# A graph network on one core: accumulations closed by their last product, five adjacency units loaded during the batches, and the sums normalised in five blocks

## The diff under test

- A chunk's accumulation in PSUM ends with its last product; before, a product with zeros followed that closed the whole bank.
- A rank column is one comparison with a scalar on VectorE; before, it had a multiplication by ones too. VectorE makes 8 of a group's 17 columns, before 10, and ScalarE the rest.
- Five of the 30 adjacency units (four resident ones and one of the ring) are loaded before the last row is stored; the buffers of the batches were moved for it.
- The message sums are normalised by five blocks: four times in seven parts that stand between batches on VectorE, and the last block behind the batches. The high half is made by VectorE too, before by ScalarE.
- A memset of one row of 3200 elements goes from VectorE to GpSimd, and TensorE waits for it.

```diff
+CLOSES = {(n, max(u for u, (g, _, _) in enumerate(BATCHES[n][1]) if any(p[0] == c for p in window_pieces(g))), c)
+          for n, done in DONE_AT.items() for _, c in done}
...
+EARLY = (0, 1, 8, 9)
...
-BY_DVE = 10
+BY_DVE = 8
...
+        at[0] = 2 * UNIT
+        zeros_h = carve([CHUNK], F16)
+        msg16 = [carve([BT, 2 * C], F16) for _ in range(DEEP)]
+        assert at[0] <= 16 * TP
...
+        others = [k for k in range(n_res) if k not in EARLY]
         for c, q in units:
-            if q in RESIDENT:
-                resident_of[c, q] = len(resident_of)
+            if q == RESIDENT[0] and c < len(EARLY):
+                resident_of[c, q] = EARLY[c]
+            elif q in RESIDENT:
+                resident_of[c, q] = others.pop(0)
...
+                if a in (2 * UJ + 2, 2 * UJ + 4):
+
+                    for k in range(2):
+                        sp.wait_ge(line_stored[k], 32 * len(range(k, 2 * UJ, 2)))
+                    c = (a - 2 * UJ - 2) // 2
+                    sp.dma_start(res[EARLY[c]], unit_source(c, RESIDENT[0])).then_inc(res_loaded[EARLY[c]], 16)
+                if a == 4 * UJ + 1:
+                    for k in range(2):
+                        sp.wait_ge(line_stored[k], 32 * len(range(k, 4 * UJ, 2)))
+                    sp.dma_start(ring[2], unit_source(0, 3)).then_inc(streamed[2], 16)
+                if a == NJ - 2:
+                    sp.wait_ge(picks_ready, LAST_OF[NJ - 2] + 1)
+                    for c in (2, 3):
+                        sp.dma_start(res[EARLY[c]], unit_source(c, RESIDENT[0])).then_inc(res_loaded[EARLY[c]], 16)
...
+                    if i is None and ((c, q) == (0, 3) or (q == RESIDENT[0] and c < len(EARLY))):
+                        continue
                     if (c, q) in streamed_of:
                         v = streamed_of[c, q]
-                        sp.wait_ge(unit_used, i * (2 * STREAMED) + (r0 * STREAMED + v + 1))
+                        if i is None:
+                            sp.wait_ge(unit_used, v + 1)
+                        else:
+                            sp.wait_ge(unit_used, i * (2 * STREAMED) + (r0 * STREAMED + v + 1))
...
-            stream(0, 0)
+            stream(None, 0)
...
+            pool.wait_ge(iotas_ready, 5)
+            nc.gpsimd.memset(h0t[C:C + 1, :], 1.0).then_inc(w_folded, 1)
...
+                pool.wait_ge(streamed[2], 16)
+                land(nc.gpsimd.dma_start(ring[2], unit_source(0, 3)))
+                for c, k in enumerate(EARLY):
+                    pool.wait_ge(res_loaded[k], 16)
+                    land(nc.gpsimd.dma_start(res[k], unit_source(c, RESIDENT[0])))
+                settle()
...
-            act.wait_ge(h1_ready, 1)
-            nc.scalar.activation(hh[0][0][:, :, 0:C], norm_c, ACT.Copy, scale=H_UP).then_inc(hi_ready, 1)
...
-            nc.vector.memset(h0t[C:C + 1, :], 1.0)
...
-                    last = nc.vector.scalar_tensor_tensor(out=is_rank[g % 2][:, t, :], in0=iota_h, scalar=rank_x[g % 2][:, t:t + 1],
-                                                          in1=ones, op0=ALU.is_equal, op1=ALU.mult)
+                    last = nc.vector.tensor_scalar(is_rank[g % 2][:, t, :], iota_h, rank_x[g % 2][:, t:t + 1], None, ALU.is_equal)
...
+            def normalise(q, part):
+
+
+                own = slice(q * UJ, (q + 1) * UJ)
+                x, out, sq = z_acc[:, own, :], norm_c[:, own, :], norm_s[:, own, :]
+                mean, var, neg, rstd = (v[:, own] for v in stat)
+                wide = (lambda v: v.unsqueeze(2).to_broadcast([P, UJ, C]))
+                high = hh[0][0][:, own, :]
+                if part == 0:
+                    dve.wait_ge(sums_out, 2 * (q + 1) * UJ)
+                    dve.wait_ge(pq_stored, 48)
+                    link(nc.vector.tensor_reduce(out=mean, in_=x, axis=AX.X, op=ALU.add))
+                    link(nc.vector.tensor_scalar(neg, mean, -1.0 / C, None, ALU.mult))
+                    link(nc.vector.tensor_tensor(out, x, wide(neg), ALU.add))
+                if part == 1:
+                    link(nc.vector.tensor_tensor(sq, out, out, ALU.mult))
+                    link(nc.vector.tensor_reduce(out=var, in_=sq, axis=AX.X, op=ALU.add))
+                    link(nc.vector.tensor_scalar(neg, var, 1.0 / C, LN_EPS, ALU.mult, ALU.add))
+                if part == 2:
+                    rsqrt_begin(link, rstd, neg)
+                if part in (2, 3, 4):
+                    rsqrt_step(link, rstd, mean, neg)
+                if part == 5:
+                    link(nc.vector.tensor_tensor(sq, out, wide(rstd), ALU.mult))
+                    link(nc.vector.tensor_scalar(out, sq, 0.0, None, ALU.max))
+                    link(nc.vector.tensor_scalar(high[:, :, 0:C], out, H_UP, None, ALU.mult))
+                if part == 6:
+                    dve.wait_ge(mix_loaded, 16)
+                    nc.vector.scalar_tensor_tensor(out=x, in0=out, scalar=mix[:, 0:1], in1=x, op0=ALU.mult, op1=ALU.add)
+                    link(nc.vector.scalar_tensor_tensor(out=high[:, :, C:2 * C], in0=out, scalar=H_UP, in1=high[:, :, 0:C],
+                                                        op0=ALU.mult, op1=ALU.subtract))
+                    link(nc.vector.tensor_scalar(hh[0][1][:, own, :], high, A_HI, None, ALU.mult))
...
-            dve.wait_ge(sums_out, 2 * NJ)
-            link(layernorm_relu(z_acc[:], norm_c, norm_s))
-            dve.sem_inc(h1_ready, 1)
-            dve.wait_ge(mix_loaded, 16)
-            link(nc.vector.scalar_tensor_tensor(out=z_acc[:], in0=norm_c, scalar=mix[:, 0:1], in1=z_acc[:],
-                                                op0=ALU.mult, op1=ALU.add))
-            dve.wait_ge(hi_ready, 1)
-            link(nc.vector.scalar_tensor_tensor(out=hh[0][0][:, :, C:2 * C], in0=norm_c, scalar=H_UP,
-                                                in1=hh[0][0][:, :, 0:C], op0=ALU.mult, op1=ALU.subtract))
-            link(nc.vector.tensor_scalar(hh[0][1], hh[0][0], A_HI, None, ALU.mult))
+                for q in range(NQ - 1):
+                    if 0 <= n - 4 - LAST_OF[q * UJ + UJ - 1] < PARTS:
+                        normalise(q, n - 4 - LAST_OF[q * UJ + UJ - 1])
+
+            for part in range(PARTS):
+                normalise(NQ - 1, part)
...
-                dve.wait_ge(hi_ready, k + 2)
+                dve.wait_ge(hi_ready, k + 1)
...
-                                                    start=False, stop=False)
-                for _, c in DONE_AT.get(n, ()):
-                    whole = ps[CHUNK_BANK[c % 3]][:, :] if c < NC - 1 else ps[7][:, 0:LAST_AT + TOP]
-                    last = nc.tensor.matmul(whole, zeros_h[:, 0:P], zeros_h[:, 0:CHUNK if c < NC - 1 else LAST_AT + TOP],
-                                            start=False, stop=True)
+                                                    start=False, stop=(h == 1 and (n, u, c) in CLOSES))
...
+            pe.wait_ge(adjacency_final, 1)
```

More of the change, by code:

```diff
@@ L286, in gnn_kernel @@
         is_node = [carve([2, BT * P], F16) for _ in range(DEEP)]
-        zeros_h = carve([CHUNK], F16)
         edge_src = [carve([BT, P], F16) for _ in range(DEEP)]
@@ L291, in gnn_kernel @@
         msg = [carve([BT * C], F32) for _ in range(DEEP)]
-        msg16 = [carve([BT, 2 * C], F16) for _ in range(DEEP)]
         line16 = [carve([ROW // NJ], F16) for _ in range(2)]
+        assert at[0] <= ARENA - UNIT and stage_at + 2 * PLACES * P <= 8 * UNIT and 10 * UNIT <= stage_at + 4 * PLACES * P
         fold_h = sb("fold_h", [P, 2, C], F16)
@@ L331, in gnn_kernel @@
         line_stored = [sem(f"line_stored{k}") for k in range(2)]
-        h1_ready = sem("h1_ready")
         res_loaded = [sem(f"res_loaded{k}") for k in range(n_res)]
@@ L732, in link, with rsqrt_begin @@
                 dve.wait_ge(dve_step, done[0])
-            def rsqrt(did, y, t, v):
+            def rsqrt_begin(did, y, v):
                 yi = y.bitcast(I32)
@@ L738, in rsqrt, with rsqrt_step @@
                 did(nc.vector.tensor_scalar(yi, yi, -1.0, RSQRT_MAGIC, ALU.mult, ALU.add))
+            def rsqrt_step(did, y, t, v):
+                did(nc.vector.scalar_tensor_tensor(out=t, in0=y, scalar=-0.5, in1=v, op0=ALU.mult, op1=ALU.mult))
+                did(nc.vector.tensor_tensor(t, t, y, ALU.mult))
+                did(nc.vector.scalar_tensor_tensor(out=y, in0=t, scalar=1.5, in1=y, op0=ALU.add, op1=ALU.mult))
+            def rsqrt(did, y, t, v):
+                rsqrt_begin(did, y, v)
                 for _ in range(3):
-                    did(nc.vector.scalar_tensor_tensor(out=t, in0=y, scalar=-0.5, in1=v, op0=ALU.mult, op1=ALU.mult))
-                    did(nc.vector.tensor_tensor(t, t, y, ALU.mult))
-                    did(nc.vector.scalar_tensor_tensor(out=y, in0=t, scalar=1.5, in1=y, op0=ALU.add, op1=ALU.mult))
+                    rsqrt_step(did, y, t, v)
             def layernorm_relu(x, out, sq):
@@ L927, in chunk_low @@
```

(5 more changed lines are left out.)

## The computation

```python
h = relu(layernorm(x))
e = concat(h[src], h[dst] - h[src])             # per edge
m = silu(batchnorm(e @ W.T))
x = x + segment_sum(m, src)
H = X = relu(layernorm(x))
Z = w[0] * H
for l in range(1, 11):
    H = segment_sum(edge_weight * H[src], dst)
    n = norm(H, axis=1)
    H = H / (n + 1e-8) * tanh(n + 1e-8)
    Z = Z + w[l] * H
out = x + Z
```

## The kernel as it stood

| what | before |
|---|---|
| median of 3 runs | 1699.05 us (1698.56 to 1707.71) |
| the profiled execution: its time, its span | 1696.59 us, 1695.0 us |
| 160 to 250 us (slots): busy PE, DVE, ACT, POOL | 58.34, 90.00, 52.94, 41.85 us; granted clock 0.88 |
| 500 to 700 us (batches): busy PE, DVE, ACT, POOL | 194.41, 150.54, 127.05, 117.45 us; granted clock 1.00 |
| rank columns of VectorE, mean of one, 170 to 330 us | 486 ns |
| closing matmuls, count and mean of one, 500 to 900 us | 122, 357 ns (by the chain of waits 0.23 us each) |
| 1230 to 1300 us (layers): busy PE; DMA | 68.81 us; 337 GB/s, share 0.91 |
| DMA at about 965 us, two slices of 1.75 us | 211 and 234 GB/s, between 425 and 433 |

### One profiled run, no edit

The page is one execution under the profiler, slowest core; times in us unless marked ns, Lnnn a source line. Parts: engine busy times, 40 slices in busy tenths (PEclk is TensorE's granted clock), DMA queues, the critical chain, the costliest instruction groups (busy, mean ns, idle before and its releaser), DMA issues.

```text
span 1695.0 us, 47983 instructions
## 1 busy us (share of the span) xinstructions
PE 1459.1 (86%) x18794; PEld 1016.5 (60%) x18794; DVE 1132.5 (67%) x3247; ACT 648.4 (38%) x1678; POOL 470.4 (28%) x851
## 2 busy tenths in 40 slices
PE   3566666659999999999999588999999999999996
PEld 3455555549999889889999333444444444444442
DVE  7999999957777777777777534454553544544544
ACT  1455555536666666666666111111111111111111
POOL 0244444425565555555555100000000000000000
PEclk9789889979999999999999799999999999999998
DMA  2300000046555566555564699989989998898984
GB/s 52 78 14 3 4 4 3 4 159 236 214 212 210 199 231 237 218 205 204 205 236 156 249 425 422 352 332 350 341 321 351 338 347 329 340 347 333 355 328 165
DMA packets 84445, 385.95 MB, mean 228 GB/s; under 512 B 30651, under 2 KB 33930, under 8 KB 53258
## 3 DMA queue, kind: packets, MB, share of 16 engines
q1 hardware_dynamic: 84234, 383.15, 60.9%
HBM read 339.21 MB, written 43.91 MB: 226 GB/s over the span
## 4 chain that ended last, share of the span: by engine, by line
PE 67%; issue 10%; DMA 7%; POOL 7%; DVE 6%; ACT 1%; SPq 0%; POOLq 0%; DVEq 0%; ACTq 0%
PE bank L1229 34%; PE bank L1176 7%; DMA arena<-adjacency 6%; PE bank L1137 4%; POOL arena L465 4%; PE bank L1166 4%; PE bank L1138 3%; PE bank L1144 2%; PE bank L1146 2%; PE bank L1147 2%; PE bank L1145 2%; PE bank L1180 2%; PE bank L1174 2%; POOL arena L458 1%; POOL arena L468 1%
## 5 line engine op out<-in xcount | busy, mean ns | idle before, releaser
L1229 PE MATMUL bank<-arena,hh_all 128*128 128x512 f16 (+1 forms) x3500 | 685.3, 353 | 36.9 <-ACTq L685 20.0
L1229 PEld LDWEIGHTS bank<-arena,hh_all 128*128 128x128 f16 x3500 | 302.6, 98 | 391.4 <-DMA arena<-adjacency 29.6
L671 ACT ACTIVATE arena<-bank 128x512 f16<-128x512 f32 x325 | 191.2, 588 | 207.3 <-PE bank L1138 194.3
L1176 PE MATMUL bank<-arena 128*128 128x96 f16 (+15 forms) x2978 | 246.0, 200 | 1.0 <-issue 0.8
L965 DVE TENSOR_TENSOR arena<-bank,arena 128x384 f32<-128x384 f32 x325 | 177.4, 546 | 82.2 <-PE bank L1138 80.9
L1176 PEld LDWEIGHTS bank<-arena 128*128 128x128 f16 x2978 | 211.9, 97 | 18.3 <-issue 0.7
L586 POOL TENSOR_TENSOR arena<-arena 128x256 f16<-128x256 f32 x325 | 212.1, 652 | 25.9
L1166 PE MATMUL bank<-arena 128*128 128x128 f16 x1274 | 217.1, 218 | 0.9 <-POOL arena L586 0.9
L866 DVE SCALAR_TENSOR_TENSOR arena<-arena 128x128 f16<-128x128 f16 x480 | 204.1, 486 | 0.0
L1021 DVE TENSOR_REDUCE n_sq<-square 128x4 f32<-128x256 f32 (+1 forms) x70 | 27.3, 390 | 258.1 <-ACT square L705 256.6
L584 POOL CAST arena<-arena 128x256 f16<-128x256 f32 x325 | 127.8, 393 | 230.8 <-ACT arena L676 228.3
(11 more groups left out here) (182 smaller groups left out, 2438.4 us busy)
## 6 DMA issues: line engine op xcount, KB each, us to landing
arena<-adjacency SPq DMA_DIRECT2D x192, 1280.0 KB, 8.0
arena<-slot_rows SPq DMA_DIRECT2D x44, 1632.0 KB, 11.1
adjacency<-arena SPq DMA_DIRECT2D x25, 1536.0 KB, 5.9
arena<-slot_rows SPq DMA_DIRECT2D x4, 1600.0 KB, 9.3
arena<-slot_rows SPq DMA_DIRECT2D x2, 1664.0 KB, 9.6
slot_rows<-arena SPq DMA_DIRECT2D x74, 0.5 KB
arena<-q_halves SPq DMA_DIRECT2D x47, 24.0 KB
p_rows<-hh_all SPq DMA_DIRECT2D x1, 800.0 KB, 5.3
```

Source lines behind the costliest of these rows:

```text
L671: nc.scalar.activation(edge_src[n % DEEP][:, 0:nt, :], ps[0][:, 0:nt * P].rearrange("p (t b) -> p t b", b=P), ACT.Copy).then_inc(src_out, 1)
L1176: last = nc.tensor.matmul(bank, edges, edge_dst[n % DEEP][:, u, w0:w0 + wide, 1 - h], start=False, stop=False)
L1229: last = nc.tensor.matmul(ps[ACC[c]][:, 0:nd], hh[r0 % 2][part][:, j, :], a[:, part, :], start=(j == 0 and part == 0), stop=(j == NJ - 1 a ...
```

## Expected

It took VectorE, then TensorE, to bound the slots, TensorE (97% busy) the batches and loads the first layer. Slots, closings, first layer, setup and normalising summed as 1699 - 48 - 39 - 17 - 2 + 5 = 1598 us, range 1560 to 1640.

## Measured

The edit saved 3.0% of the run time.

The changed kernel takes 1649.71 us (1648.40 to 1653.66), before 1701.07 in the same comparison; the ratio is 0.970 with a 95% interval of 0.966 to 0.973.

What follows compares the result with a forecast made beforehand.

Steps and rivals of the forecast that it cites:

- Slots: Slot stage, 48 groups: with lighter rank columns VectorE stops setting the pace; 48 x 1.0 = 48 us less.
- the floor: Slot stage: TensorE's own work of 5.91 - 1.03 = 4.9 us a group becomes the bound once VectorE falls below it.
- Setup: Setup: the memset moved off VectorE saves 2 us.
- Closings: Batches: removing the closing matmuls gives 37 us, all on the path, counted as 39 with their gaps.
- Normalising between batches: Batches: 28 parts of about 1 us each on VectorE, which has some 25% idle; 5 us allowed as lost.
- First layer: First layer, waiting for loads: five of 30 units loaded early save 15.4 us, 17 with the pause before the first product.
- the shortened normalising gives no more, since the loads bind: End of the batches: shorter normalising adds nothing to the 17 us, because the first layer waits for loads.
- Layers: Rest of the layers: no term in the forecast's sum; the stage table gives its forecast as 0.
- The way to slower: Early loads and normalising hold back picks, 0.4 us in each of 325 batches, rank columns gain nothing: 1773 us; slower 0.02.

## Review

### Why the prediction was wrong

The main cause of the measured outcome: the slot stage gave 61 us (48 groups of 5.91 us became 48 of 4.64; with that part of the change undone the kernel took 1715.3 us), and the first layer 14. The other gains were taken back, mostly by the supply of TensorE's instructions, which cost 28 us more in the layers and 23.9 - 6.9 = 17 us more in the batches, and by 11 us of the normalising. So 51 us were left of the 101 forecast.

- **Slots, forecast 48 us less, measured 61.** That VectorE's columns set the pace was right; a column's median fell from 339 to 242 ns. What failed is the floor: TensorE's own work, taken as 4.9 us a group, was to become the bound. It was read from one group in which the granted clock was 0.71; in the group ahead, at 1.00, TensorE idled 2.71 of 5.92 us, which leaves 3.2. After the change the granted clock is 1.00 (its 2.4 GHz level), sixteen matmuls that took 2.86 us in the group that was read take 1.64, and TensorE idles 1.42 us of 4.64. VectorE remains the bound, so the 13 us over the forecast come from a misread term.
- **Setup, forecast 2 us less:** the first ranks are ready 3.6 us sooner (61.5 us, before 65.1); about right.
- **Closings, forecast 39 us less, all on the path.** The step from "TensorE is busy for 97% of the time" to "all on the path" failed. With the closings put back into the changed kernel the batches took 599.5 us, without them 582.2: 17.3 us. Most of the rest went into waits at the borders of TensorE's instruction blocks, 9.8 us with them and 23.9 without: with the closings in, the next block more often came in time. Another 4 went into waits at the opening zeros of the blocks of nodes (7.4 us with them, 11.2 without).
- **Normalising between batches, forecast 5 us lost, measured 11** (batches of 571.1 us with it all behind them). It was read as a share of VectorE's idle time; TensorE waited for the picks 15 times, 11.5 us in all, in the batches where seven parts follow one another.
- **First layer, forecast 17 us less, measured 14.** The loads bind, as forecast. The step "the shortened normalising gives no more, since the loads bind" failed: the loads go on only when the first products free the ring's buffers. With all normalising behind the batches the first product came 26 us later, and so, by 25 us, did the last wait for a load. So the 14 us rest on the shortened normalising as well; what it and the early loads give singly no run shows.
- **Layers, forecast no change, measured 28 us more.** This step wasn't written down at all: that the layers' code is untouched was taken to mean that their time is. The 350 matmul and weight-load instructions that went, less one wait, moved TensorE's loop by 349 instructions, so that it touches eight blocks of 256 instructions and no longer seven. It was loaded anew in each pass, with about 9 us lost at each of three jumps back. With 93 idle instructions ahead of the loop, which bring it back to seven blocks, the changed kernel took 1626.5 us and not 1649.7 (ratio to the kernel before 0.956, 0.954 to 0.959); with 163, which bring it to eight, the kernel before took 1728.4 and not 1701.1.
- **The way to slower,** early loads and normalising holding back the picks by 0.4 us a batch, came true only in small: 11 us from the normalising.

Left open: with the closings back the batches are 21 us slower than before, and 13 us of waits in the normalising batches and 3 at the borders explain 16 of them. The other 5 are busy time of TensorE (567.5 us, before 562.2, for the same matmuls), with no cause shown. The early loads' own share was not tried alone.

### What to carry to other kernels

A change that takes instructions away moves everything behind them: if a later loop's time changes without a reason, compare the packets on the instruction queue of the two pages, and shift the loop by idle instructions at a place where its engine waits anyway. An engine that is busy for 97% is the bound only until its next limit; the "issue" waits in its list of waits, which no other engine and no load ended, show how near the instruction supply is. Idle time of an engine is no store: four times seven parts of about 1 us, in an engine with a quarter of its time idle, still cost 11 us, as the results that TensorE waited for came late where seven parts follow one another.

### What the runs showed of the hardware

- **Instruction blocks.** TensorE's instructions come in packets of 16,384 bytes, 256 instructions. A loop of 1,635 that touches seven blocks is loaded once, the same loop touching eight is loaded anew in every pass: 9 packets, and at each jump back a stop of 3.6 to 5.3 us and a second of 1.2 to 1.8 (the five runs with eight blocks). In the changed kernel the two stops make 4.8 to 6.1 us of about 9 lost at a jump, and the granted clock is 0.82 or 0.83 in a slice of 20 us at each, which is part of the rest. The Trainium skill, "Runtime: NRT & Kernel Launch", section "Instruction fetch mechanics", states 16 KiB blocks and 128 KiB for TensorE, and that a taken branch whose target isn't in the current window of two pages forces a fetch. The packets' size and the stop at the jump agree. The window of two pages doesn't: here a jump back over seven blocks fetched nothing, and the measured limit lies between seven and eight. The page calls the cost of a block's border mostly hidden; in the batches it was 23.9 us of 582.
- **GpSimd holds up VectorE.** The shapes of one line, as the view of the rank column's line in the changed kernel gives them (min/median/max ns):

```profile
L912 DVE TENSOR_SCALAR arena<-arena x384: 235/242/1639, 62.6 to 282.1; 128x128 f16<-128x128 f16 x192
```

  The longest, up to 1.64 us, are one in each of the 48 groups, and all 48 run beside GpSimd's product of 1.61 us. The same line of the kernel before:

```profile
L866 DVE SCALAR_TENSOR_TENSOR arena<-arena x480: 333/339/1761, 66.2 to 346.8; 128x128 f16<-128x128 f16 x160
```

  The Trainium skill, "Advanced Engine Details and Errata", section "VectorE Performance Modes", notes that VectorE's second SBUF port is shared with GpSimd and that instructions of both block each other when VectorE uses two ports. The trace agrees, with about 1.4 us of each group; that this comparison uses two ports no run shows.
- **The clock of a waiting TensorE.** In the slot stage its granted clock went between its two levels while VectorE kept it waiting (0.88 in the mean from 160 to 250 us, where TensorE was busy for 58 of 90); with shorter groups it was 1.00 from 80 to 270 us (63 busy of the same 90).
